# Attention stage of a one-block vision transformer: sums of the softmax inverted in a 100x8 layout, twelve buffers of exponentials, two of V

**Trace summary.** One profiled execution on the slowest core, in us unless ns is written; L12 is line 12 of the kernel. 1 busy time (PEld: TensorE's weight loads), 2 busy tenths in 40 slices (PEclk: granted clock), 3 DMA queues, 4 the chain that ended last, 5 costly groups with the idle time before them and its releaser, 6 DMA issues.

```text
span 1807.5 us, 41731 instructions
## 1 busy us (share of the span) xinstructions
PE 1448.1 (80%) x11806; PEld 846.6 (47%) x11806; DVE 1430.0 (79%) x2863; ACT 1023.6 (57%) x2005; POOL 420.5 (23%) x540
## 2 busy tenths in 40 slices
PE   5999858888887878987898888888798476666765
PEld 5999824444444444444444444444444233333332
DVE  4557827878778787788878888777878789999997
ACT  0000035666666565566656666555656378888887
POOL 6444400000000000000000000000000166666664
PEclk9999956768769686589758787666957567778778
DMA  7899712222223232233223232222323222223232
GB/s 238 272 278 299 223 48 76 89 89 86 81 89 96 85 96 84 80 97 92 85 79 94 83 97 86 85 85 86 90 78 90 83 62 83 83 78 87 83 87 65
DMA packets 154934, 192.00 MB, mean 106 GB/s; under 512 B 40208, under 2 KB 117072, under 8 KB 154576
## 3 DMA queue, kind: packets, MB, share of 16 engines
q1 hardware_dynamic: 99120, 154.10, 28.4%
q10 hardware_dynamic: 55776, 37.45, 7.0%
HBM read 156.99 MB, written 34.50 MB: 106 GB/s over the span
## 4 chain that ended last, share of the span: by engine, by line
PE 51%; issue 19%; DVE 18%; ACT 7%; ACTq 2%; DMA 2%; DVEq 1%; POOL 0%; SPq 0%
PE psum L1054 10%; PE psum L1170 10%; PE psum L1110 8%; DVE pi L923 7%; PE psum L1158 5%; PE psum L1117 5%; PE psum L1127 4%; PE psum L1192 3%; PE psum L1129 2%; DVE qkb L787 2%; DVE xring L1012 2%; ACT qki L519 2%; ACT wraw L557 1%; DVE yb L1037 1%; ACT att L533 1%
## 5 line engine op out<-in xcount | busy, mean ns | idle before, releaser
L557 ACT ACTIVATE wraw<-psum 128x788 f32<-128x788 f32 (+1 forms) x384 | 316.2, 824 | 255.1 <-DVE pi L923 249.2
L902 DVE RECIPROCAL weff<-psum 128x197 f32<-128x197 f32 x192 | 267.7, 1394 | 213.8 <-PE psum L1170 213.8
L923 DVE TENSOR_TENSOR pi<-wraw,weff 128x788 int16<-128x788 f32 (+1 forms) x384 | 380.7, 991 | 0.3 <-DMA weff<-z_row 0.3
L701 POOL TENSOR_TENSOR h<-hin,att 128x192 f32<-128x192 f32 (+1 forms) x128 | 83.8, 655 | 1122.2 <-ACT att L533 1122.2
L1170 PE MATMUL psum<-wraw,sa_cols 128*32 128x197 f32 (+1 forms) x3072 | 270.2, 433 | 15.6 <-DVE weff L902 15.2
L1110 PE MATMUL psum<-xT,w1b 96*128 96x197 bf16 x1536 | 239.8, 310 | 43.2 <-ACT xT L515 43.2
L519 ACT ACTIVATE qki<-psum 128x394 int16<-128x394 f32 x384 | 178.3, 494 | 89.1 <-PE psum L1110 88.3
L1110 PEld LDWEIGHTS psum<-xT,w1b 96*128 96x128 bf16 x1536 | 154.2, 118 | 148.9 <-issue 91.0
L1054 PE MATMUL psum<-weff,xring 128*128 128x192 f32 (+1 forms) x1168 | 196.7, 331 | 19.5 <-DVE weff L746 16.8
L787 DVE TENSOR_SCALAR pT<-pi,lo,hi 128x788 bf16<-128x788 int16 (+1 forms) x384 | 190.7, 497 | 24.9
L1054 PEld LDWEIGHTS psum<-weff,xring 128*128 128x128 f32 (+1 forms) x1168 | 192.8, 192 | 20.5 <-DVE weff L746 16.8
(11 more groups left out here) (108 smaller groups left out, 2017.1 us busy)
## 6 DMA issues: line engine op xcount, KB each, us to landing
weff<-z_row SPq DMA_DIRECT2D x192, 394.0 KB, 3.4
xring<-xt SPq DMA_DIRECT2D x98, 384.0 KB, 4.3
tin<-h_att SPq DMA_DIRECT2D x49, 192.0 KB, 2.5
tres<-h_att ACTq DMA_DIRECT2D x49, 192.0 KB, 2.6
out<-oo ACTq DMA_DIRECT2D x49, 192.0 KB, 2.6
h_res<-hp ACTq DMA_DIRECT2D x96, 96.0 KB, 3.8
hin<-h_res SPq DMA_DIRECT2D x64, 96.0 KB
h_att<-h SPq DMA_DIRECT2D x64, 96.0 KB
```

Of the source, the lines that this page charges most:

```text
L557: act.activation(ex[0:r, u, :, :].rearrange("p (a h) n -> p a h n", a=2), psum[0:r, 2 * (u % 2):2 * (u % 2) + 2, 0:2 * N] .rearrange("p a ...
L902: v.reciprocal(zinv[:, g, :], psum[:, 4, 0:N]).then_inc(s_zinv, 1)
L923: v.tensor_tensor(pi[0:r, t, :, 0:N], ex[0:r, w % U1, :, :], zb[0:r, g, :, :], ALU.mult).then_inc(s_pi, 1)
```

**Starting point.**

| | before |
|---|---|
| median of 3 runs | 1808.92 us |
| the profiled execution's own time | 1809.49 us |
| its span in the trace | 1807.5 us |
| mean granted TensorE clock | 0.765 |
| busy: TensorE / VectorE / ScalarE / GpSimd | 80% / 79% / 57% / 23% |

**Reference program.**

```python
def reference(x, ...):
    h = tok_ref(x, tok_W, tok_b)                  # shifted patch embedding, 3840 -> 192
    h = concatenate([cls_tok, h], axis=1)
    h = h + attn_ref(layernorm(h), ...)
    h = h + ffn_ref(layernorm(h), ...)            # two ternary linear layers, silu gate
    return h

def attn_ref(x, ...):
    qkv = fake_quant(x, sx1, zx1) @ fake_quant(ww1, sw1, zw1).T
    q, k, v = split(qkv, 3, axis=-1)              # then split in 12 heads
    dots = einsum('bhnd,bhmd->bhnm', fake_quant(q, sq, zq), fake_quant(k, sk, zk)) * scale
    a = softmax(dots, axis=-1)
    out = einsum('bhnm,bhmd->bhnd', fake_quant(a, sa, za), fake_quant(v, sv, zv))
    return fake_quant(out, sx2, zx2) @ fake_quant(ww2, sw2, zw2).T + bb2
```

**Change tried.**

- The ring of exponentials grows from six to twelve buffers; `wraw`, `weff`, `wmix` and `xring` become parts of one tensor, so that the ring and `zb` fit over them.
- The inversion of a group now takes six steps: ScalarE copies the bank of sums (128x197) to `zs`; SyncE stores four rows of it to DRAM, with three padding elements behind each; SyncE loads them as 100 partitions x 8; VectorE inverts 100x8; SyncE stores that; SyncE loads it copied to all partitions.
- TensorE reuses the bank of sums after ScalarE's copy, before it was after VectorE's inversion.
- Multiplication and clipping stand nine and ten slots behind the unit instead of five and six; the pieces of `SLOTS` move accordingly, and the loop over images has one more step at its end.
- `vi` has two buffers, one for each parity of the image.

```diff
-        SLOTS = [[("v", 3, 0), ("o", 2, -2), ("xt", 0, 1)],
-                 [("qk", 0, 1), ("qk", 1, 1), ("v", 0, 1)],
-                 [("o", 0, -1), ("qk", 2, 1)],
+        SLOTS = [[("v", 3, 0), ("o", 0, -2), ("xt", 0, 1)],
+                 [("qk", 0, 1), ("qk", 1, 1), ("y", 0, -3)],
+                 [("o", 1, -2), ("qk", 2, 1), ("y", 1, -3)],
                  [("qk", 3, 1), ("qk", 4, 1), ("qk", 5, 1)],
-                 [("o", 1, -1), ("y", 0, -2)],
-                 [("y", 1, -2), ("v", 1, 1), ("v", 2, 1)]]
+                 [("o", 2, -2), ("v", 0, 1)],
+                 [("v", 1, 1), ("v", 2, 1)]]
...
-        TT_LAG, CLIP_LAG = 5, 6
+        TT_LAG, CLIP_LAG = 9, 10
...
             def spread(b, u):
+                old, g_old = 3 * b + u // 2 - 3, u // 2
+                new, g_new, image_new = 3 * b + u // 2 - 1, (u // 2 - 1) % 3, b - 1 if u == 0 else b
+                if has_unit(b, u - 6):
+                    wait_apart(sp, s_zinv, old + 1)
+                    wait_apart(sp, s_zb[g_old], 16 * (b - 1))
+                    sp.dma_start(z_inv[g_old, :].rearrange("(p k) -> p k", k=8), zti[:, g_old, :])\
+                      .then_inc(s_zinvst[g_old], 16)
                 if has_unit(b, u - 2):
...
-                    sp.dma_start(z_row[g, :, :], zinv[0:128:32, g, :]).then_inc(s_zrow[g], 16)
-                    wait_apart(sp, s_zrow[g], 16 * image + 16)
-                    sp.dma_start(zb[:, g, :, :].rearrange("p h n -> p (h n)"),
-                                 z_row[g, :, :].rearrange("h n -> (h n)").partition_broadcast(128))\
-                      .then_inc(s_zb[g], 16)
+                    wait_apart(sp, s_zs, new + 1)
+                    wait_apart(sp, s_zt[g_new], 16 * image_new)
+                    sp.dma_start(z_sum[g_new, :].rearrange("(h n) -> h n", h=4), zs[0:128:32, g_new, :])\
+                      .then_inc(s_zst[g_new], 16)
+                if has_unit(b, u - 6):
+                    wait_apart(sp, s_zinvst[g_old], 16 * b)
+                    wait_apart(sp, s_pi, 2 * old - 4)
+                    sp.dma_start(zb[:, g_old, :, :].rearrange("p h n -> p (h n)"),
+                                 z_inv[g_old, :].partition_broadcast(128)).then_inc(s_zb[g_old], 16)
+                if has_unit(b, u - 2):
+                    wait_apart(sp, s_zst[g_new], 16 * image_new + 16)
+                    wait_apart(sp, s_zinv, new - 2)
+                    sp.dma_start(zt[:, g_new, :], z_sum[g_new, :].rearrange("(p k) -> p k", k=8))\
+                      .then_inc(s_zt[g_new], 16)
...
         def _(act):
...
-                        wait(act, s_pi, U - 5)
+                        wait(act, s_pi, U - 11)
...
+                    if u % 2 == 0 and has_unit(b, u - 2):
+                        G, g = 3 * b + u // 2 - 1, (u // 2 - 1) % 3
+                        act.wait_ge(s_zsum, G + 1)
+                        wait(act, s_zst[g], 16 * (b - 1 if u == 0 else b))
+                        act.activation(zs[:, g, 0:N], psum[:, 4, 0:N], ACT.Copy).then_inc(s_zs, 1)
...
# VectorE
-                    if u % 2 == 0 and has_unit(b, u - 2):
-                        G, g = 3 * b + u // 2 - 1, (u // 2 - 1) % 3
-                        dve.wait_ge(s_zsum, G + 1)
-                        v.reciprocal(zinv[:, g, :], psum[:, 4, 0:N]).then_inc(s_zinv, 1)
-                    if u == 1 and exists(b, 0):
+                    if u % 2 == 0 and has_unit(b, u - 6):
+                        g = u // 2
+                        dve.wait_ge(s_zt[g], 16 * b)
+                        wait(dve, s_zinvst[g], 16 * (b - 1))
+                        v.reciprocal(zti[:, g, :], zt[:, g, :]).then_inc(s_zinv, 1)
+                    if u == 5 and exists(b, 0):
...
# TensorE
                         if w % 2 == 0:
-                            wait(pe, s_zinv, G)
+                            wait(pe, s_zs, G)
```

More of the change, by code:

```diff
@@ L6, in vit_tower_kernel @@
 def vit_tower_kernel(nc, xt, w_tok, tok_b, cls_tok, w1t, w2t, bb2, quant, w_in_t, g_in, w_out_t, g_out,
-                     h_res, x_int, h_att, z_row, out):
+                     h_res, x_int, h_att, z_sum, z_inv, out):
     fp32, bf16, i16, i32 = mybir.dt.float32, mybir.dt.bfloat16, mybir.dt.int16, mybir.dt.int32
@@ L76, in vit_tower_kernel @@
         clsb = sb("clsb", [B, D], fp32)
[L78 to L81, removed]
+        NR, NF, ND = KC * 5 * D, 4 * KC * D, 4 * D
+        big = sb("big", [128, NR + NF + ND + PACK * KC * 128], fp32)
+        wraw = big[:, 0:NR].rearrange("p (a b c) -> p a b c", a=KC, b=5)
+        weff = big[:, NR:NR + NF].rearrange("p (a b c) -> p a b c", a=4, b=KC)
+        wmix = big[:, NR + NF:NR + NF + ND].rearrange("p (a b c) -> p a b c", a=2, b=2)
+        xring = big[:, NR + NF + ND:].rearrange("p (a b) -> p a b", a=PACK)
         hb = sb("hb", [128, 2, PACK, D], fp32)
@@ L90, in vit_tower_kernel @@
         xb = sb("xb", [128, 2, PACK, D], bf16)
-        stage = wraw[:, :, :, :].rearrange("p a b c -> p (a b c)")
+        stage = big[:, 0:NR]
         stage_i = sb("stage_i", [128, 2 * 3 * INNER], i16)
@@ L107, in vit_tower_kernel @@
         qkb = sb("qkb", [128, 2, 12, N + 1], bf16)
-        vi = sb("vi", [128, 2, INNER], i16)
+        vi = sb("vi", [128, 2, 2, INNER], i16)
         vb = sb("vb", [128, 2, 2, INNER], bf16)
-        ex = stage[:, 0:24 * N].rearrange("p (u h n) -> p u h n", u=6, h=4)
-        spare = weff[:, :, :, :].rearrange("p a b c -> p (a b c)")
+        ZW = N + 3
+        NEX = 48 * N
+        ex = big[:, 0:NEX].rearrange("p (u h n) -> p u h n", u=12, h=4)
+        zs = sb("zs", [128, 3, ZW], fp32)
+        zb = big[:, NEX:NEX + 12 * ZW].rearrange("p (g h n) -> p g h n", g=3, h=4)
+        zt = sb("zt", [4 * ZW // 8, 3, 8], fp32)
+        zti = sb("zti", [4 * ZW // 8, 3, 8], fp32)
         sa_cols = sb("sa_cols", [128, 32], fp32)
-        zinv = spare[:, 0:3 * N].rearrange("p (g n) -> p g n", g=3)
-        zb = spare[:, 3 * N:15 * N].rearrange("p (g h n) -> p g h n", g=3, h=4)
         pi = sb("pi", [128, 2, 4, N + 1], i16)
@@ L158, in vit_tower_kernel @@
         s_zsum = sem("softmax_summed")
+        s_zs = sem("softmax_sum_read")
+        s_zst = [sem(f"softmax_sum_stored_{g}") for g in range(3)]
+        s_zt = [sem(f"softmax_sum_loaded_{g}") for g in range(3)]
         s_zinv = sem("softmax_inverse_ready")
+        s_zinvst = [sem(f"softmax_inverse_stored_{g}") for g in range(3)]
         s_zb = [sem(f"softmax_inverse_spread_{g}") for g in range(3)]
-        s_zrow = [sem(f"softmax_inverse_stored_{g}") for g in range(3)]
         s_pi = sem("probs_int16_ready")
@@ L190, in vit_tower_kernel @@
         STORED = [PACK * LAST * 16 + 16 * 10, PACK * LAST * 16]
-        CONST_STEPS = 20
+        CONST_STEPS = 21
         PEEL = P_IN - 2
@@ L353, in over_images @@
         def over_images(eng, step):
-            for b in range(-1, 3):
+            for b in range(-1, 5):
                 step(b, b % 2)
[L358 to L361, removed]
+            with eng.Fori(0, (B - 8) // 2) as i:
+                step(2 * i + 5, 1)
+                step(2 * i + 6, 0)
+            for b in range(B - 3, B + 3):
                 step(b, b % 2)
@@ L403, in spread @@
             def spread(b, u):
-                if has_unit(b, u - 2):
-                    G, g = 3 * b + u // 2 - 1, (u // 2 - 1) % 3
[L407 to L410, removed]
-                    sp.dma_start(z_row[g, :, :], zinv[0:128:32, g, :]).then_inc(s_zrow[g], 16)
-                    wait_apart(sp, s_zrow[g], 16 * image + 16)
-                    sp.dma_start(zb[:, g, :, :].rearrange("p h n -> p (h n)"),
-                                 z_row[g, :, :].rearrange("h n -> (h n)").partition_broadcast(128))\
-                      .then_inc(s_zb[g], 16)
+                old, g_old = 3 * b + u // 2 - 3, u // 2
[5 more added lines that the diff above has]
+                      .then_inc(s_zinvst[g_old], 16)
+                if has_unit(b, u - 2):
+                    wait_apart(sp, s_zs, new + 1)
[12 more added lines that the diff above has]
+                      .then_inc(s_zt[g_new], 16)
             def store_h2(image, par):
@@ L422, in image_step @@
             def image_step(b, par):
-                nxt = 1 - par
                 spread(b, 0)
[L425 to L434, removed]
                 if exists(b, 2):
@@ L438, in image_step @@
                     load_xq(b + 2, par)
+                spread(b, 2)
+                if has_unit(b, -2 * U1):
+                    wait_apart(sp, s_h2, 2 * b - 6)
+                    if has_unit(b, -4 * U1):
+                        store_h2(b - 4, par)
+                    for t, (t0, r) in enumerate(TOK):
+                        sp.dma_start(hin[0:r, par, t, :], h_res[bass.ds(b - 2, 1), t0:t0 + r, :]
+                                     .rearrange("a n d -> (a n) d")).then_inc(s_hin[par], 16)
                 spread(b, 4)
@@ L442, in _ @@
             over_images(sp, image_step)
+            sp.wait_ge(s_h2, 2 * B - 2)
```

(45 more changed lines are left out.)

**Effect.** The changed kernel takes 1572.34 us (median of four runs) against 1810.01 us for the kernel before on the same chip. One of the changed kernel's four runs, 1616.13 us at a mean granted clock of 0.697, was in a slower state and is left out of the ratio; the other three lie between 1569.57 and 1572.94 us.

The account below looks back on a forecast made before the run. The attention stage was taken as the bound, VectorE limiting at full clock and TensorE at half. 2.4 us less an image over 64 images, 154 us, minus some 25 us given back, led to 1680 us, range 1590 to 1780.

Parts of the forecast that it names:

- VectorE is the limit at full clock: Attention stage at full clock: VectorE sets about 15.8 us an image before; with the change an estimated 13.5 us.
- At half clock TensorE stays the limit: Attention stage at half clock: TensorE sets the time before and after the change, 19.5 us an image.
- The shares of the clock: Attention stage: half clock about half the time; same shares give 15.9 us an image, slightly longer full clock 15.5.
- The ramp and the longer way give back some 25 us: Attention stage: one more step of ramp and the longer way of the sums cost some 25 us.
- The extra DMAs: Attention stage, way of the sums: the added DMAs have three to four slots each and lie off the path.
- The estimate of 13.5 us at full clock: Attention stage after the change: TensorE 12, VectorE 10.5, ScalarE 12 us an image; with waits for each other 13.5.
- ScalarE's waits for the multiplication: Attention stage, 700 to 960 us: ScalarE's 57.6 us of these waits should shrink with twelve buffers.
- The forecast of the slower side: Attention stage: half clock for 80% of it, 18.1 us an image, kernel near 1845 us; chance of slower 0.08.

**Why the prediction was right in direction and wrong in size.**

**The cause.** The kernel got faster mainly because VectorE no longer inverts 128x197 sums three times an image. With only that shortened in the kernel before (8 of 197 columns inverted), it took 1583.42 us against 1804.12, nearly all that the change brings (1572.34 against 1810.01). With only the ring of twelve buffers, the lags and the new order of products, and the old inversion kept, it took 1789.22 us. With the changed kernel kept and only VectorE's time put back (a constant 128x197 tile inverted three times an image), it took 1682.98 us: VectorE's time by itself is worth 111 of the 238 us there, what it does to the clock included (0.82 in the stage against 0.94).

**VectorE is the limit at full clock: right.** Its image lost 3 x (1394 - 194) ns = 3.6 us. In stretches at full granted clock of over 9 us an image took 15.5 us before (443 us, 544 VectorE instructions, 19 an image; VectorE busy for 90%, TensorE for 73%) and 13.9 us after (647 us, 886). The forecast said 15.8 and 13.5.

**"At half clock TensorE stays the limit", about 19.5 us an image: right.** Counted by TensorE's 144 matmuls an image, the half-clock stretches of over 9 us pass an image in 19.6 us before (487 us, 3573 matmuls) and 20.5 us after (83 us, 584).

**The shares of the clock: the step that failed.** The prediction took half clock for about half of the stage before and said that "with the same shares an image comes to 15.9 us; a TensorE with fewer gaps may keep the full clock a little longer, so I take 15.5". The measured stage has 14.2 us, because half clock fell from 48% of the time to 12% (mean clock 0.76 and 0.94 from 320 to 1000 us). "A little" was the mis-sized term: it was put at 0.4 us an image, 26 us in all. Of the stage as a whole 2.4 us an image were forecast, 154 us; 3.9 us came, 252 us. The full-clock rates account for 15.5 - 13.9 = 1.6 us an image, 102 us, if images are counted by VectorE's instructions; counted by matmuls the same stretches give 16.3 (3928 matmuls) and 13.6 us (6842), 169 us. The other 83 to 150 us, 1.3 to 2.3 us an image, go with the smaller share of half clock. That split is arithmetic on traces, and no closer than this range.

What was tested is the mechanism. With eight matmuls per unit added to TensorE in the kernel before, and nothing taken away, the clock stayed at 1.00 for the whole stage, and the kernel went from 1804.12 to 1765.71 us. With the inversion cut to 8 columns and nothing added, the stage's clock went from 0.76 to 0.88. So more work on TensorE raises the clock here, and relieving VectorE does it too. The Trainium skill, "TensorE: Matmul & The Clock Gate", Part 1, says that "the default state is throttled, and activity releases the throttle"; the run with the added matmuls agrees, with 0.923 as the mean clock of its execution against 0.763. The trace of before agrees less plainly: from 802.5 us on TensorE shows no gap, and the clock is half until 814.7 us. By that rule alone relieving VectorE raises the clock, and this was the place to give it its weight. That the gaps as such make the clock fall, and not how much or what the matmuls between them compute, is not shown.

**How much passes through the clock** can be estimated on the short inversion. Without added matmuls the inversion of 8 columns is worth 221 us; between two kernels with four matmuls per unit added, compared in their stretches at full clock, 16.7 against 14.4 us an image, 148 us. By this estimate two thirds remain at constant clock and one third came with the clock. The plain difference of the two kernels with added matmuls is 198 us, since the one with the long inversion still ran part of the stage at half clock (0.95).

**The ramp and the longer way give back some 25 us: too much.** The first multiplication starts 9.5 us later (275.2 against 265.7 us), what follows the last is 1.6 us longer: 11 us.

**The extra DMAs "lie off the path": wrong, at a price that is open.** After the change VectorE waits 44.0 of 260 us for the copied inverses, and a third of the chain of waits there (32.8%) is SyncE standing at the landing of the small store of inverses. SyncE does four DMAs a group in order, and has become what the chain runs through. The estimate of 13.5 us at full clock against 13.9 measured leaves 0.4 us an image, about 26 us, for it and everything else; no run took the wait away.

**ScalarE's waits for the multiplication "should shrink": right, and worth little.** They fell from 57.6 us to nothing in 260 us. But they fell just as far in the kernel with the ring alone, which measured 1789.22 us, and with them still at 25.0 us the short inversion reached 1583.42 us. By themselves they cost little.

**What VectorE's time alone doesn't explain.** With three inversions of a constant 128x197 tile added to the changed kernel the time rose to 1682.98 us only, not to 1789. There VectorE is 91% busy; in the kernel with the ring alone it is 81% busy, and its inversion waits 45.8 of 260 us for TensorE's sums. That the old inversion cost twice, as work and by its place between two engines, fits this but is argued, not shown: the short inversion of 208 ns in the same place still waits 36.9 of 260 us for sums, at 1583.42 us. How the 106 us between the two kernels divide between that wait and the other differences (a copy on ScalarE that frees the bank of sums, two more DMAs) was not tried.

**The forecast of the slower side**, a clock at half for 80% of the stage, had the right lever and the wrong sign. The stage's half-clock share fell from 48% to 12%.

**What to carry to other kernels.**

Where the granted clock moves between its two levels, measure the time of a loop at each, and treat their shares as something that the change will move: here relief of VectorE counted once in the rate at full clock and again in the time at half. An operation that takes its time by the elements of a partition is worth laying out over more partitions when the engine that does it is the limit; test that by shrinking it alone before building the longer route. A deeper ring can remove the wait that the profile shows in front of it and gain little, as here, where the engine behind it was the limit.

**What the runs showed of the hardware.**

- Adding work made the kernel faster. 3072 matmuls of 128x118 moved the mean clock of the stage from 0.76 to 1.00 and made the kernel 2.4% faster.
- The page's busy share of TensorE doesn't tell which level the clock takes. At full clock, just before a fall, and in the middle of a stretch at half, the kernel before reads (busy us by engine with instructions, granted clock, DMA share, GB/s):

```profile
799.50:801.00 1.50, 0.96 (x16) 0.59 (x12) 1.26 (x1) 1.50 (x4) 0.00 (x0) 1.00 0.16 59
802.50:804.00 1.50, 1.50 (x13) 0.78 (x10) 1.46 (x2) 0.70 (x2) 0.00 (x0) 0.50 0.01 2
808.50:810.00 1.50, 1.50 (x14) 0.78 (x13) 1.46 (x4) 0.94 (x2) 0.00 (x0) 0.50 0.01 2
```

  TensorE idles 0.54 of 1.5 us before the clock falls at 801 us, and is then busy without a gap by the profile, while the clock stays at 0.50 until 814.7 us. A busy share of 83% at 1.00 (568 of 680 us, eight fillers) stands beside one of 90% at 0.88 (609 of 680 us, short inversion). So a slow stretch can look saturated and hide what made it slow.
- The inversion's time follows the elements per partition: 1394 ns for 128x197 and 208 ns for 128x8, both from PSUM. From SBUF 128x197 took 1337 ns, 57 ns less, and 100x8 took 194 ns.
